# Gated cross-attention block: value products of two key tiles in one TensorE stretch, behind the next tile's scores

### What does this kernel compute?

```python
def attention(query, ctx, mask, ...):               # B=4, S=512, SK=1601, HID=256, 16 heads of 16
    Q, K, V = split_heads(query, Wq, bq), split_heads(ctx, Wk, bk), split_heads(ctx, Wv, bv)
    energy = einsum('bhqd,bhkd->bhqk', Q, K) * scale
    energy = where(mask == 0, -1e9, energy)
    attn = softmax(energy, axis=-1)
    out = einsum('bhqk,bhkd->bhqd', attn, V)
    return out @ Wo + bo
x = x + tanh(g_xattn[0]) * attention(layernorm(x), ctx_1024, mask, ...)
x = x + tanh(g_ffn[0]) * ffn(layernorm(x), ...)     # 256 -> 1024 -> 256, binarized weights, exact gelu
```

### What was edited?

The value products of tiles kt-2 and kt-1 are put behind the scores of tile kt when kt is 2, 4, ..., 12; behind the scores of odd tiles stand none. Tile 12's products stay behind the scores of the next group's tile 0. Each engine walks the same list; the waits are counted from it.

```diff
@@ -181,9 +181,10 @@
         for h in range(HG):
             steps.append(("S", gi, kt, h))
             fill()
-        if kt:
-            steps.append(("V", gi, kt - 1))
-        elif gi:
+        if kt and kt % 2 == 0:
+
+            steps.extend([("V", gi, kt - 2), ("V", gi, kt - 1)])
+        elif kt == 0 and gi:
             steps.extend([("V", gi - 1, KT - 1), ("O", gi - 1)])
         fill()
     steps.append(("L", gi))
```

### Where does the old version spend its time?

How to read it: one execution, slowest core, us unless ns; L and a number is a source line. 1 busy time by engine, 2 the same in 40 slices (tenths; PEclk the granted TensorE clock), 3 DMA queues, 4 the chain that set the end, 5 groups by cost and what they waited for, 6 DMA issues and landing times. The chain is left out here.

```text
span 1018.7 us, 16080 instructions
## 1 busy us (share of the span) xinstructions
PE 871.4 (86%) x4883; PEld 363.1 (36%) x4960; DVE 716.6 (70%) x2488; ACT 565.9 (56%) x1044; POOL 275.1 (27%) x342
## 2 busy tenths in 40 slices
PE   4268489999995898999989999999888998868887
PEld 2125244343232343432324433322222333334556
DVE  1559288778884676878857776888688881369774
ACT  2200255666664556667645566766576767747440
POOL 9317134424100444141014343210000142060100
PEclk9569699999997999999989999999799999979999
DMA  7454932123814321238153110570701400020001
GB/s 244 121 145 86 166 112 75 48 63 91 133 25 97 116 81 48 61 75 143 32 114 115 33 41 7 109 138 2 184 5 50 150 15 12 1 75 1 21 22 42
DMA packets 50751, 78.97 MB, mean 78 GB/s; under 512 B 13245, under 2 KB 40001, under 8 KB 49217
## 3 DMA queue, kind: packets, MB, share of 16 engines
q1 hardware_dynamic: 45480, 67.37, 28.1%
q0 software_dynamic: 2528, 7.25, 2.1%
q10 hardware_dynamic: 2648, 3.20, 1.0%
HBM read 58.04 MB, written 19.55 MB: 76 GB/s over the span
## 5 line engine op out<-in xcount | busy, mean ns | idle before, releaser
L820 DVE CUSTOM_DVE_ANT_0 junk<-ps,bias 128x401 bf16<-128x401 f32 (+1 forms) x1024 | 535.0, 573 | 172.5 <-PE ps L1129 168.6
L782 ACT ACTIVATE probs<-ps 128x512 f32<-128x512 f32 (+1 forms) x832 | 446.2, 601 | 276.0 <-PE ps L1152 214.7
L1129 PE MATMUL ps<-kst,qst 112*128 112x401 bf16 (+1 forms) x1024 | 347.4, 345 | 42.6 <-DMA qst<-qparts_d 16.8
L1152 PE MATMUL ps<-qst,kst 128*128 128x512 bf16 (+1 forms) x759 | 289.9, 387 | 36.1 <-issue 13.5
L1169 PE MATMUL ps<-probs,vals 128*32 128x512 f32 (+1 forms) x1664 | 223.7, 610 | 3.0 <-ACT probs L782 3.0
L1129 PEld LDWEIGHTS ps<-kst,qst 112*128 112x128 bf16 x1024 | 100.5, 98 | 316.0 <-DVE cmax L820 231.8
L1152 PEld LDWEIGHTS ps<-qst,kst 128*128 128x128 bf16 (+1 forms) x832 | 83.5, 101 | 137.4 <-ACT probs L782 62.9
L820 DVE DVE_READ_ACCUMULATOR2_ANT cmax<- 128x1 f32 x1024 | 84.3, 82 | 0.0
L632 POOL TENSOR_SCALAR kp<-kf 128x512 bf16<-128x512 f32 (+1 forms) x31 | 41.2, 1328 | 144.6 <-ACT kf L746 123.4
L643 POOL DMA_DIRECT2D heads_d<-outs x16 | 9.9, 621 | 222.4 <-DVE outs L835 222.4
L1169 PEld LDWEIGHTS ps<-probs,vals 128*32 128x32 f32 (+1 forms) x1664 | 32.9, 108 | 63.5 <-issue 39.6
(11 more groups left out here) (148 smaller groups left out, 646.0 us busy)
## 6 DMA issues: line engine op xcount, KB each, us to landing
kst<-kparts_d SPq DMA_DIRECT2D x30, 400.2 KB
kparts_d<-kp SPq DMA_DIRECT2D x108, 64.0 KB
qst<-qparts_d SPq DMA_DIRECT2D x96, 64.0 KB
kst<-kparts_d SPq DMA_DIRECT2D x30, 200.1 KB
c_s<-in_ctx_dram SPq DMA_DIRECT2D x11, 512.0 KB, 4.1
m_s<-in_mask_BxSxS_ik_dram SPq DMA_DIRECT2D x12, 401.0 KB, 4.6
m_s<-in_mask_BxSxS_ik_dram SPq DMA_DIRECT2D x12, 399.5 KB, 4.7
heads_d<-outs POOLq DMA_DIRECT2D x16, 256.0 KB, 2.5
```

Source lines behind the costliest of these rows:

```text
L782: nc.scalar.activation(probs[0:r, tile % PR, h, :], ps[0:r, BANK_S + n % RING_S, :], ACT.Exp, scale=SCALE).then_inc(exps, 1)
L820: nc.vector.tensor_tensor_reduce(junk[:, n % RING_C, 0:cn], ps[:, BANK_C + n % RING_C, 0:cn], bias[:, b % 2, qt, c0:c0 + cn], 1.0, LOWEST, ...
L1129: nc.tensor.matmul(ps[:, BANK_C + n % RING_C, 0:cn], qst[g][0:MAX_ROW, h, qt * P:(qt + 1) * P], kst[g][0:MAX_ROW, h, c0:c0 + cn], start=Tr ...
L1152: last = nc.tensor.matmul(ps[0:r, bank, :], kst[g][:, h, kt * P:kt * P + r], qst[g][:, h, :], start=True, stop=not mixed)
```

### What were the times without the change?

| | |
|---|---|
| time, median of 3 runs | 1023.49 us (1021.64 to 1025.28) |
| the profiled execution, its time and its span | 1020.54 us, 1018.7 us |
| mean granted TensorE clock | 0.939 |
| PE busy | 871.4 us (86%) |
| DVE busy | 716.6 us (70%) |
| ACT busy | 565.9 us (56%) |
| POOL busy | 275.1 us (27%) |
| value matmuls (L1169 PE), busy together | 223.7 us, 1664 records, 8 for one tile |
| chunk maxima (L820 DVE), with their accumulator reads | 535.0 + 84.3 us for 1024 |
| exponentials (L782 ACT) | 446.2 us for 832 |

### What happened to the run time?

The edit cost 1.8% of the run time.

The changed kernel takes 1042.12 us (median of 4 runs, 1038.07 to 1044.14) against 1024.38 us of the kernel before in the same comparison: 1.0185 times as long, 95% interval 1.015 to 1.0219 (the two medians divided give 1.0173, inside it). It is slower, clear of the noise; whether by more than 2% these runs leave open. The profiled execution has a span of 1036.3 us, against 1018.7.

A forecast was written before the change was run, and what follows sets the result against it. The prediction took TensorE to bound the attention: 96 joined stretches at 0.18 us save 17 us, 6 us come back, so 11 us are gained, for 1012 us. The range was 1001 to 1028 us.

The forecast's parts named there:

- TensorE bounds the attention: In the attention, TensorE was taken to bound the time: 181 of 200 us busy, against VectorE 147 and ScalarE 120.
- Its waits for the maxima are small: In the attention, TensorE's waits for VectorE's row maxima were put at only 10.8 us in 700 us.
- A joined stretch saves 0.18 us: Joining two value-product stretches saves TensorE 0.08 us on entry and 0.10 us on leaving, 96 times: 17 us.
- the second entry: Going from a 401-column matmul into a value-product stretch was said to lose TensorE 0.08 us: 0.26 us against 0.18.
- 6 us come back: Behind joined stretches, late VectorE and ScalarE make TensorE wait on full rings: 0.06 us each, 6 us in all.
- The price of 0.60 us: VectorE's time for one chunk by the table, 0.60 us, so 1.8 us for three filled banks.
- The side named as strongest against the forecast: Starved VectorE and ScalarE can't catch up; each joined stretch costs 0.25 us of TensorE waits, giving 1030 us; slower 0.22.

### Why was the prediction wrong?

**The main cause.** The change made the kernel 1.0185 times as long (1042.12 against 1024.38 us) because it bunches TensorE's value products, two tiles' in one stretch, and VectorE, which takes row maxima from a ring of three PSUM banks, gets nothing to do meanwhile. When a stretch of products begins, VectorE has about two chunks left, some 1.15 us of work. A single stretch of 1.00 us left it idle for 0.38 us, a joined one of 1.86 us leaves it idle for 1.24 us: the 0.86 us of difference is idle time to the last hundredth. Behind the stretch VectorE works without a gap at 0.495 us a chunk, and from the fourth chunk matmul on each waits for a bank. In the middle of the groups that have little but scores and chunks VectorE sets the pace, so two tiles went from 5.87 to 6.27 us. These groups, their ends included, gave 13.0 of the 17.8 us by which the attention grew. With VectorE's chunk work cut to half the columns in both kernels, the changed one was 5 us faster (1000.66 against 1006.0 us) in place of 18 us slower. With every tile's products two tiles late but one tile at a time, the time was 1025.45 us, close to that of the kernel before (ratio 1.003, interval 1.0005 to 1.0055).

**"TensorE bounds the attention": the step that failed.** The prediction let TensorE pace the whole attention, so that every saved microsecond of it would count. It took this from busy time over 200 us that mix groups of different load, 181 us for TensorE against 147 us for VectorE. In a lean group, one with little beside scores and chunks, the kernel before was already nearly balanced. Its window (columns: window, length, then busy time of PE, PEld, DVE, ACT, POOL, granted clock, DMA share, GB/s) has VectorE busy 24.95 of 29 us, 86%:

```profile
449.00:478.00 29.00, 28.40 (x163) 8.79 (x167) 24.95 (x98) 20.18 (x40) 1.48 (x6) 1.00 0.71 124
```

A tile of 2.94 us then had 0.46 us of VectorE's room (0.38 idle and 0.08 of start-up). The joined stretch makes one idle time 0.86 us longer and takes one away with its start-up, 0.46 us: 0.40 us more for two tiles. The Trainium skill, "Perfetto Trace Analysis", section "Optimization Strategy", says that kernels can have several regimes with the most-contended engine changing between them; this trace agrees: the lean groups grew by 0.40 us on two middle tiles, while groups 1, 5 and 9, where TensorE has preparation work between the chunks, became 1.1 us shorter in sum.

**"Its waits for the maxima are small".** The prediction read 10.8 us in 700 us as TensorE's waits for VectorE's row maxima. That counts only idle time of the array. A chunk matmul is recorded as 0.34 us long, but the next matmul may start 0.17 us after it started, so a wait of up to about 0.17 us hides inside the busy time. The weight loads show the dependency that was there all along, in 24 waits in the same 29 us of the kernel before, which hold 49 chunks:

```profile
PEld ps L1129 <- DVE cmax L820: 11.5, 24, 0.8
```

Such a wait of a weight load isn't time lost by itself, as loads also run ahead. Eight of the 24 stand right behind a value stretch. The other 16 show that the ring was already full at a third of the chunks.

**"A joined stretch saves 0.18 us": right, and slightly low.** It holds TensorE for 1.86 us in place of 2 x 1.00 us, and the second entry (0.08 us) goes too: 0.22 us, of which the prediction had 0.18. (The matmul ahead of the stretch in its rows has 398 columns, not 401; from one with 401 to the stretch it is 0.27 us in place of 0.26.) With each joined stretch cut in two again by one slot of the list, a chunk in most places, two tiles of groups 1, 5 and 9 took 0.24 us more, and the kernel 1056.11 us, 14 us more than with the joined ones. With VectorE's and ScalarE's work on chunks and exponentials halved, two lean tiles took 5.44 us with the change and 5.67 without. The Trainium skill, "TensorEngine Tiling (Array Packing)", section "Key Properties", states that changing the tiling mode drains TensorE; the trace agrees as to the direction, with 0.10 us or less on either side of the 32-column stretches.

**"6 us come back": the term that was mis-sized.** The prediction let 0.06 us of new waits come back on each joined stretch. In the lean groups they are 0.62 us: 0.40 us of loss and the 0.22 us that was saved. The right inputs were in the prediction (a 1.9 us stretch, three banks, 0.60 us a chunk), but it didn't follow them through: the idle time of the engine behind the ring grows by all that the stretch grows, and the question is whether that engine has the room. The price of 0.60 us was high as well; in a row the chunks go at 0.495 us. The side named as strongest against the forecast, starved engines that can't catch up, was the one that came, with a cost over twice the 0.25 us given to it, and in the lean groups it is VectorE alone: with ScalarE's exponentials halved the lean pair still took 6.27 us.

**What stays open.** The turns from one group to the next grew by 9.5 us beyond the second tile's products that now stand there, and by 5.4 us even with VectorE's chunk work halved in both kernels; with the products late but single they grew by 0.3 us. So bunching costs at the turns, and not by VectorE's pace alone. Two parts are seen. The three turns to the next batch have 4.1 of the 9.5 us; TensorE's idle time at the first of them grew from 4.63 to 6.03 us, and why was not isolated. The turns behind groups 0, 4 and 8, with masks and most preparation, have another 4.1 us, of the 6.0 us by which these groups grew. In group 0 the last joined stretch ran at a granted clock of half, 1.2 in place of 2.4 GHz, behind a wait of 0.50 us of TensorE for the mask column. It took 2.98 us in place of the 1.92 us of other joined stretches:

```profile
180.80 2.98 PE L1170 MATMUL ps<-probs,vals 128*32 128x512 f32 x16
```

The window from 179 to 184 us has a granted clock of 0.66, and the same place before, behind a wait of 0.49 us, has 1.00:

```profile
179.00:184.00 5.00, 4.50 (x21) 1.14 (x22) 2.48 (x10) 1.42 (x3) 0.00 (x0) 0.66 0.02 4
...
175.00:180.00 5.00, 4.25 (x24) 1.17 (x20) 4.71 (x21) 2.64 (x5) 0.00 (x0) 1.00 0.00 1
```

No run isolates what the clock costs over the kernel. Nor is it settled why, with VectorE and ScalarE both relieved, the kernels with and without the change took the same (989.85 and 988.17 us) while lean tiles kept the saving; the changed one had the lower granted clock in all four runs (0.925 to 0.934 against 0.936 to 0.946). A deeper chunk ring, which would give VectorE more to live on, was not tried: all eight PSUM banks are taken (three for scores, three for chunks, one for preparation, one for the sums), and eight per partition is what the Trainium skill, "PSUM — Partial Sum Buffer", section "Specifications (TRN2)", states.

### What carries over to other kernels?

Before making a stretch of one engine longer, ask for each engine behind a ring how much work it still holds when the stretch begins; what the stretch adds beyond that is idle time of that engine, in full (0.86 us here), and it is free only if the engine has that much room between two stretches. Read that room in the leanest stretch of the kernel, not in an average over stages (86% busy here, against 73% in the average). A sum of waits of TensorE that is small doesn't say that TensorE sets the pace; look at the releasers of its weight loads, and see whether the time of a tile adds up from the other engine's instructions.

### What did the runs show of the hardware?

An uneven order of single stretches of value products was dearer than one long stretch: with 13 stretches a group the kernel took 1025 us evenly spaced, and 1056 us in pairs with one slot between, over the 1042 us of the joined ones. Chunks of 401 columns on VectorE follow each other at 0.495 us though each is recorded as 0.57 and an accumulator read of 0.08 us: the records of neighbours overlap, so the rate is to be taken from starts.
